# Attention scores from 32-row contractions on four row groups, without a stack, in a two-layer graph network

### What does this kernel compute?

```python
def _L0_gnn_ref(feature, graph, weight, wq, wk):
    output = einsum('bni,io->bno', feature, weight)
    q = einsum('bni,io->bno', feature, wq)
    k = einsum('bni,io->bno', feature, wk)
    alpha = einsum('bno,bmo->bnm', q, k)
    alpha = softmax(maximum(alpha, 0.0) * (graph != 0), axis=1)
    return einsum('bnm,bmo->bno', alpha, output)

def _L1_gnn_ref(x, mask, Wq, bq, Wk, bk, Wv, bv, Wo, bo):
    q = heads(x @ Wq + bq)            # 16 heads of 32
    k = heads(x @ Wk + bk)
    v = heads(x @ Wv + bv)
    scores = einsum('bhqd,bhkd->bhqk', q, k) / sqrt(32)
    scores = where(mask[:, None] == 0, -inf, scores)
    attn = softmax(scores, axis=-1)
    out = einsum('bhqk,bhkd->bhqd', attn, v).transpose(0, 2, 1, 3).reshape(b, s, 512)
    return out @ Wo + bo

x = layernorm(x + _L0_gnn_ref(x, adj, ...))
x = layernorm(x + _L1_gnn_ref(x, adj, ...))
```

### Which lines change?

The stack and its DMAs go away. The step S now makes all 16 heads of an image: for each of the four 128-feature tiles t and each of the three HI/LO terms, four matmuls with 32 rows each, one on each row group r of the array, which add into s_bank[r] (four score banks instead of two). What VectorE did in S is now a step of its own, sm, one for each bank, and a quad of heads is now heads r, r+4, r+8, r+12. q and k are double buffered in SBUF. To make room in PSUM, the front banks are three instead of four, and fin uses them too. There are four P buffers instead of two and six buffers of masked scores instead of four; the halves of x and of y have tiles of their own instead of sharing one. PASS is a new order.

```diff
-SM_BUFS = 4
-P_BUFS = 2
+SM_BUFS = 6
+P_BUFS = 4
-STACK_DMAS = 3 * 4
 PASS = [
...
 ]
-FRONT_JOBS = ("t", "alpha", "z", "g", "q", "k", "v")
+FRONT_JOBS = ("t", "alpha", "z", "g", "q", "k", "v", "fin")
-        parts = sb("parts", [P, GB, 2, D], F16)
+        x_p = sb("x_p", [P, GB, 2, D], F16)
+        y_p = sb("y_p", [P, GB, 2, D], F16)
-        qk = sb("qk", [P, 2, 2, KT, TOK], F16)
+        qk = sb("qk", [P, 2, 2, 2, KT, TOK], F16)
-        q_st = sb("q_st", [3 * DH, 4, KT, TOK], F16)
-        k_st = sb("k_st", [3 * DH, 4, KT, TOK], F16)
-        fbank = [ps(f"front{i}") for i in range(4)]
-        s_bank = [ps(f"s_bank{i}") for i in range(2)]
-        pv_bank, fin_bank = (ps(n) for n in ("pv_bank", "fin_bank"))
+        fbank = [ps(f"front{i}") for i in range(3)]
+        s_bank = [ps(f"s_bank{i}") for i in range(4)]
+        pv_bank = ps("pv_bank")
...
-                elif what in ("stack_q", "stack_k"):
-                    n = int(what == "stack_k")
-                    dst, split_as = ((q_st, (HI, LO, HI)), (k_st, (HI, HI, LO)))[n]
-                    if k == 0:
-                        sp.wait_ge(f_free, jobs_done(g, "qk"[n], KT - 1))
-                        wait(sp, s_full, count(g, STEPS, 0))
-                    for row, part in enumerate(split_as):
-                        sp.dma_start(dst[row * DH:(row + 1) * DH, k, :, :],
-                                     qk[k * DH:(k + 1) * DH, n, part, :, :]).then_inc(stacked[n], 16)
...
                 elif what == "S":
-                    n, quad = divmod(k, QUADS)
-                    if k == 0:
-                        for loaded in stacked:
-                            pe.wait_ge(loaded, count(g, STACK_DMAS * 16, STACK_DMAS * 16))
-                    wait(pe, sm_ready, count(g, STEPS, k - 1))
-                    for h in range(4):
-                        mm = pe.matmul(s_bank[k % 2][:, h * P:(h + 1) * P], q_st[:, h, quad, n * P:(n + 1) * P],
-                                       k_st[:, h, quad, n * P:(n + 1) * P], start=True, stop=True)
+                    if k == 0:
+                        for projected in ("q", "k"):
+                            pe.wait_ge(f_free, jobs_done(g, projected, KT - 1))
+                    wait(pe, sm_ready, count(g, STEPS, 4 * k))
+                    tok = slice(k * P, (k + 1) * P)
+                    for t in range(KT):
+                        for n, (a, b) in enumerate([(HI, HI), (HI, LO), (LO, HI)]):
+                            for r in range(4):
+                                rows = slice(r * DH, (r + 1) * DH)
+                                mm = pe.matmul(s_bank[r][:, t * P:(t + 1) * P], qk[rows, g % 2, 0, a, t, tok],
+                                               qk[rows, g % 2, 1, b, t, tok], start=(n == 0), stop=(n == 2))
                     mm.then_inc(s_full, 1)
...
                 elif what == "fin":
                     pe.wait_ge(oT_turned, count(g, 16 * GB, 16 * (k + 1)))
-                    wait(pe, z_ready, count(g, GB, k))
+                    bank = bank_for()
                     for t in range(KT):
-                        mm = split_product(fin_bank[:, :], lambda p: oT[:, p, t, :], lambda p: W_O[:, p, t, :], t, KT)
-                    mm.then_inc(fin_full, 1)
+                        mm = split_product(bank[:, :], lambda p: oT[:, p, t, :], lambda p: W_O[:, p, t, :], t, KT)
+                    mm.then_inc(f_full, 1)
...
-                elif what == "S":
+                elif what == "sm":
                     n, quad = divmod(k, QUADS)
...
-                    dve.wait_ge(s_full, count(g, STEPS, k + 1))
+                    dve.wait_ge(s_full, count(g, GB, n + 1))
```

More of the change, by code:

```diff
@@ L53 @@
 MASKED = 1.0e30
-SM_BUFS = 4
-P_BUFS = 2
+SM_BUFS = 6
+P_BUFS = 4
 PT_BUFS = 4
-STACK_DMAS = 3 * 4
 PASS = [
-    ("xT", 1, 0), ("P", 10, 2), ("exp", 11, 2), ("pT", 11, 2), ("o", 1, 2), ("x_parts", 1, 0), ("P", 11, 2), ("PV", 6, 2),
-    ("o_parts", 1, 2), ("q", 2, 1), ("PV", 7, 2), ("xT", 2, 0), ("x_parts", 2, 0), ("q", 3, 1), ("oT", 1, 2), ("xT", 3, 0),
-    ("S", 14, 2), ("stack_q", 0, 1), ("exp", 12, 2), ("P", 12, 2), ("exp", 13, 2), ("x_parts", 3, 0), ("stack_q", 1, 1),
[18 rows of a table removed]
-    ("exp", 10, 1), ("x_parts", 0, -1),
[21 rows of a table added]
 ]
-FRONT_JOBS = ("t", "alpha", "z", "g", "q", "k", "v")
+FRONT_JOBS = ("t", "alpha", "z", "g", "q", "k", "v", "fin")
 HI_JOBS = ("t", "z", "q", "k", "v")
@@ L213, in graph_layers @@
         mask_ready = sem("mask_ready")
-        stacked = [sem("stacked_q"), sem("stacked_k")]
         yb_ready = sem("yb_ready")
@@ L228, in graph_layers @@
         oT_turned = sem("oT_turned")
-        fin_full = sem("fin_full")
-        z_ready = sem("z_ready")
         bn1 = sem("bn1")
@@ L258, in front_bank @@
             return fbank[job_at[(*job, g)] % len(fbank)]
-        def yT_read(g):
-            return max(jobs_done(g, what, KT - 1) for what in ("q", "k", "v"))
         def raw(words):
@@ L269, in graph_layers @@
         raw_k0 = yb[:, :, :]
-        raw_w = [raw(parts[:, :, :, :].rearrange("p a b c -> p (a b c)")), raw(v_p[:, :, :, :].rearrange("p a b c -> p (a b c)")),
+        raw_w = [raw(x_p[:, :, :, :].rearrange("p a b c -> p (a b c)")), raw(v_p[:, :, :, :].rearrange("p a b c -> p (a b c)")),
                  raw(yT[:, :, :, :, :].rearrange("p a b c d -> p (a b c d)")), raw(bT[:, :, :, :].rearrange("p a b c -> p (a b c)"))]
-        raw_o = sm[:, :, :, :].rearrange("p a b c -> p a (b c)")
+        raw_o = sm[:, 0:4, :, :].rearrange("p a b c -> p a (b c)")
         raw_w.append(raw_o)
-        q0T = raw(qk[:, 0, :, :, :].rearrange("p a b c -> p (a b c)"))
-        k0T = raw(qk[:, 1, :, :, :].rearrange("p a b c -> p (a b c)"))
+        q0T = raw(qk[:, 0, 0, :, :, :].rearrange("p a b c -> p (a b c)"))
+        k0T = raw(qk[:, 0, 1, :, :, :].rearrange("p a b c -> p (a b c)"))
         split = [W_0, W_Q, W_K, W_V, W_O]
-        setup_bank = fbank + s_bank + [pv_bank, fin_bank]
+        setup_bank = fbank + s_bank + [pv_bank]
         bv_all = o_sb[:, :].rearrange("p (t n) -> p t n", t=KT)
@@ L303, in step @@
                     sp.dma_start_transpose(xT[:, k, :, :, :].rearrange("p a t n -> p (a t) n"),
-                                           parts[:, k, :, :].rearrange("p a d -> p (a d)")).then_inc(xT_turned, 16)
+                                           x_p[:, k, :, :].rearrange("p a d -> p (a d)")).then_inc(xT_turned, 16)
                 elif what == "adjT":
@@ L310, in step @@
                     if k == 0 and g:
-                        sp.wait_ge(f_full, yT_read(g - 1))
+                        for reader in ("q", "k", "v"):
+                            sp.wait_ge(f_full, jobs_done(g - 1, reader, KT - 1))
                     sp.dma_start_transpose(yT[:, k, :, :, :].rearrange("p a t n -> p (a t) n"),
-                                           parts[:, k, :, :].rearrange("p a d -> p (a d)")).then_inc(yT_turned, 16)
-                elif what in ("stack_q", "stack_k"):
-                    n = int(what == "stack_k")
-                    dst, split_as = ((q_st, (HI, LO, HI)), (k_st, (HI, HI, LO)))[n]
-                    if k == 0:
-                        sp.wait_ge(f_free, jobs_done(g, "qk"[n], KT - 1))
-                        wait(sp, s_full, count(g, STEPS, 0))
-                    for row, part in enumerate(split_as):
-                        sp.dma_start(dst[row * DH:(row + 1) * DH, k, :, :],
-                                     qk[k * DH:(k + 1) * DH, n, part, :, :]).then_inc(stacked[n], 16)
+                                           y_p[:, k, :, :].rearrange("p a d -> p (a d)")).then_inc(yT_turned, 16)
                 elif what == "pT":
@@ L326, in step @@
                     sp.dma_start_transpose(pT[:, k % PT_BUFS, :, :, :].rearrange("p a h n -> p (a h) n"),
-                                           p_p[:, k % P_BUFS, :, :].rearrange("p a m -> p (a m)")).then_inc(pT_turned[k % PT_BUFS], 16)
+                                           p_p[:, count(g, STEPS, k) % P_BUFS, :, :].rearrange("p a m -> p (a m)")).then_inc(pT_turned[k % PT_BUFS], 16)
                 elif what == "oT":
                     sp.wait_ge(olo_ready, count(g, GB, k + 1))
-                    wait(sp, fin_full, count(g, GB, k))
+                    if k:
+                        sp.wait_ge(f_full, jobs_done(g, "fin", k - 1))
+                    elif g:
+                        sp.wait_ge(f_full, jobs_done(g - 1, "fin", GB - 1))
                     sp.dma_start_transpose(oT[:, :, :, :].rearrange("p a t n -> p (a t) n"),
@@ L400, in step @@
                     for n in range(GB):
-                        mm = split_product(bank[:, n * P:(n + 1) * P], lambda p: parts[:, n, p, k * P:(k + 1) * P], lambda p: p0[:, p, n, :], 0, 1)
+                        mm = split_product(bank[:, n * P:(n + 1) * P], lambda p: x_p[:, n, p, k * P:(k + 1) * P], lambda p: p0[:, p, n, :], 0, 1)
                     mm.then_inc(f_full, 1)
@@ L441, in step @@
```

(50 more changed lines are left out.)

### What did one profiled run look like?

How to read it: one execution, slowest core, us unless ns; L and a number is a source line. 1 busy time by engine, 2 the same in 40 slices (tenths; PEclk the granted TensorE clock), 3 DMA queues, 4 the chain that set the end, 5 groups by cost and what they waited for, 6 DMA issues and landing times.

```text
span 2858.6 us, 58570 instructions
## 1 busy us (share of the span) xinstructions
PE 2594.3 (91%) x20552; PEld 1391.8 (49%) x20552; DVE 2208.1 (77%) x4052; ACT 1965.3 (69%) x6286; POOL 818.9 (29%) x1416
## 2 busy tenths in 40 slices
PE   6899999999999989899999999999999999989985
PEld 3444555544555544455444545444545444445542
DVE  4478877778888778877778877778877778877786
ACT  3367766767767667766767767767766667766776
POOL 0123332123333123322223332223332233331232
PEclk9999999999999999999999999999999999999997
DMA  4487777877777777667787777787767776667765
GB/s 142 97 158 150 146 151 146 163 162 155 147 155 144 158 157 151 143 140 150 164 162 147 149 144 153 163 165 144 152 142 151 163 159 142 152 140 157 162 138 110
DMA packets 1059926, 426.77 MB, mean 149 GB/s; under 512 B 982192, under 2 KB 998576, under 8 KB 1059632
## 3 DMA queue, kind: packets, MB, share of 16 engines
q1 hardware_dynamic: 1059632, 423.03, 71.8%
HBM read 49.55 MB, written 33.55 MB: 29 GB/s over the span
## 4 chain that ended last, share of the span: by engine, by line
DVE 23%; SPq 17%; ACT 16%; POOL 12%; DMA 11%; PE 11%; issue 10%; ACTq 0%; DVEq 0%; POOLq 0%
SPq L321 12%; ACT e L525 7%; DMA pT<-p_p 7%; PE front L346 6%; DVE sm L646 4%; DVE p_p L546 4%; DMA adjT<-adj 3%; DVE bT L546 3%; PE fin_bank L346 3%; POOL ln L696 3%; SPq L326 3%; POOL ln L693 2%; POOL parts L702 2%; ACT y_sb L501 2%; DVE v_p L546 1%
## 5 line engine op out<-in xcount | busy, mean ns | idle before, releaser
L525 ACT ACTIVATE e<-sm,nmax 128x128 f32<-128x128 f32 x2048 | 790.1, 388 | 22.1 <-DVE nmax L650 21.4
L546 DVE SCALAR_TENSOR_TENSOR p_p<-e,p_p 128x512 f16<-128x512 f32 x512 | 392.3, 766 | 234.4 <-ACT p_p L533 233.8
L705 POOL TENSOR_TENSOR o_p<-o_sb,o_p 128x512 f16<-128x512 f32 x128 | 150.9, 1179 | 1474.1 <-ACT o_p L538 1474.1
L533 ACT ACTIVATE p_p<-e 128x512 f16<-128x512 f32 x512 | 319.7, 624 | 320.2 <-DMA pT<-p_p 314.5
L346 PE MATMUL fin_bank<-W_O,oT 128*128 128x512 f16 x1536 | 428.2, 438 | 12.4 <-DMA oT<-o_p 12.4
L525 ACT ACTIVATION_READ_ACCUMULATOR e<-sm,nmax 128x1 f32 x2048 | 385.2, 188 | 0.0
L650 DVE TENSOR_REDUCE nmax<-sm 128x4 f32<-128x512 f32 x512 | 351.3, 686 | 17.7
L346 PE MATMUL front<-xT,W_A 128*128 128x512 f16 x1536 | 346.7, 381 | 19.9 <-DMA xT<-parts 12.4
L346 PE MATMUL front<-yT,W_Q 128*128 128x512 f16 x1536 | 349.4, 381 | 9.4 <-DMA yT<-parts 9.4
L346 PE MATMUL front<-W,bT 128*128 128x512 f16 x1536 | 351.7, 379 | 2.9 <-DVE bT L546 2.9
L346 PE MATMUL front<-W_V,yT 128*128 128x512 f16 x1536 | 353.3, 379 | 0.0
(11 more groups left out here) (86 smaller groups left out, 3477.6 us busy)
## 6 DMA issues: line engine op xcount, KB each, us to landing
q_st<-qk SPq DMA_DIRECT2D x384, 128.0 KB, 2.5
k_st<-qk SPq DMA_DIRECT2D x384, 128.0 KB, 2.5
x_sb<-in_x SPq DMA_DIRECT2D x128, 256.0 KB, 3.5
out_x<-z_sb SPq DMA_DIRECT2D x128, 256.0 KB, 2.5
adj_i<-in_adj SPq DMA_DIRECT2D x32, 256.0 KB, 5.2
pT<-p_p SPq DMA_TRANSPOSE x512, 3.2
xT<-parts SPq DMA_TRANSPOSE x128, 2.8
yT<-parts SPq DMA_TRANSPOSE x128, 2.8
```

The costliest lines, as they stand in the source:

```text
L525: act.activation(e1[:, k % 2, h, :], sm[:, k % SM_BUFS, h, :], ACT.Exp, bias=nmax[:, k % SM_BUFS, h:h + 1], accum_out=esum[:, n % 2, head: ...
L533: act.activation(p_p[:, k % P_BUFS, HI, :], e1[:, k % 2, :, :].rearrange("p h m -> p (h m)"), ACT.Copy, scale=P1_SCALE).then_inc(phi_ready, 1)
L546: return dve.scalar_tensor_tensor(out=dst, in0=src, scalar=scale, in1=hi, op0=ALU.mult, op1=ALU.subtract)
L705: pool.tensor_tensor(o_p[:, LO, :], o_sb[:, :], o_p[:, HI, :], ALU.subtract).then_inc(olo_ready, 1)
```

### How fast was the old version?

| | before |
|---|---|
| median of 3 runs | 2856.49 us (2853.31 to 2862.83) |
| the profiled execution: its time, its span | 2860.47 us, 2858.6 us |
| granted TensorE clock, mean | 0.953 |
| PE (matmul) busy | 2594.3 us, 91% |
| PEld (weight load) busy | 1391.8 us, 49%, 20552 loads |
| DVE (VectorE) busy | 2208.1 us, 77% |
| ACT (ScalarE) busy | 1965.3 us, 69% |
| POOL (GpSimd) busy | 818.9 us, 29% |
| DMA queue, share of 16 engines | 71.8%, 423.03 MB |
| stack transfers q_st, k_st | 384 + 384, 128 KB each |
| SPq L321 (stack issues) on the chain that ended last | 12% |

### Did it help?

Change in run time: -6.3%.

The changed kernel takes 2678.75 us (2675.7 to 2681.88, 4 runs) against 2858.99 us (4 runs) for the kernel before: a ratio of 0.9371, 95% interval 0.9349 to 0.9394. Its profiled span is 2674.5 us against 2858.6.

What follows compares the result with a forecast made beforehand. TensorE sets the pace: 85.2 + 1.3 (scores) - 3 (bank waits) - 2.2 (clock) = 81.3 us per group, 2602 us for 32 groups, plus 131 us less about 30 us: 2700 us, range 2610 to 2800.

Steps and rivals of the forecast that it cites:

- The shorter end: After the last group: a shorter last pass takes about 30 us off the 131 us of start and end.
- The price of the score matmuls: TensorE's score matmuls: 48 x 25 ns = 1.2 us per image, 4.8 us per group, 1.3 us more than before.
- The rival of row groups that do not overlap: Score matmuls: 48 x 57 ns = 2.7 us per image, kernel 2890 us; chance of any slower result 0.11.
- The bank waits: TensorE waiting for VectorE at score banks: four full banks per image take most waits away, say 3 us per group.
- The P buffers: Four P buffers relax ScalarE's 314.5 us of waiting; this feeds the same gaps and is not added twice.
- The queue: The stack's 24 transfer issues per group leave the queue carrying P transposes; feeds the same gaps, not added twice.
- The clock: TensorE's granted clock: with fewer gaps it falls less, some 2.2 us per group of the 4% lost.
- the three front banks: Front banks in PSUM: three instead of four give a little back; no size given.

### Why was the prediction right, and which of its steps were wrong?

**The main cause.** The gain of 6.3% (2858.99 to 2678.75 us) rests on three parts together: the new order of steps, four P buffers instead of two, and four row groups that work at the same time. They keep TensorE fed: its share of the span rose from 91% to 94%, and its idle time fell from 264.3 to 172.7 us. Undone alone in the changed kernel, the order makes it 2914.99 us (+236), the P buffers 2925.12 us (+246), and the overlap of the row groups 2801.95 us (+123). Undoing either of the first two makes the kernel slower than before. The overlap is a condition more than a source of the gain, since with it the scores cost TensorE about what they cost before. The three sum to more than the gain of 180 us, so they depend on each other, and no share of the 180 us can be given to one of them. The runs show that the gain needs these parts and not that they are enough: the kernel before was tried neither with four P buffers alone nor with its stack in the new order, and the tiles of their own for x and y and the second buffer of q and k were never undone.

**The size and the side: right, in part by luck.** 2700 us with 2610 to 2800 was forecast, 2678.75 came. The forecast put one group of images at 81.3 us instead of 85.24; on average it is 80.1 us (2485.7 us, less the 4.2 us from the first to the last start within one group, over 31 groups). The shorter end was put at 30 us and measured 20.6. The luck is that two errors stand against each other: a score term 1.3 us per group too dear, and longer waits for transposes, 2.4 us per group, that were left out. That TensorE sets the pace fits the kernel after better than the one before: it held 11% of the chain that ended last before, and 70% after.

**The price of the score matmuls: mis-sized.** The prediction took 25 ns for each pair of weight load and matmul, 1.2 us per image, and so 1.3 us per group more than before. That spacing was read from matmuls on the whole array and bounds nothing here: four matmuls on four row groups start 2 to 5 ns apart, and an image takes 0.78 us, 16 ns a pair. That is 3.1 us per group where the kernel before took 3.5. Going over from the whole array to row groups costs another 0.10 us ahead of each step (twelve matmuls from 1502.77 us should end after 0.67 us, and the step starts at 1503.54), 0.4 us per group. The Trainium skill, "TensorEngine Tiling (Array Packing)", section "Key Properties", says that a change of tiling mode drains TensorE; the trace agrees, with this gap of 0.10 us. On the way back, inside the 0.78 us, 147 ns lie between the last start of a step and the next matmul's, where 56 ns are usual. Gap included, the scores cost about the 3.5 us per group of before, not 1.3 us more.

**The rival of row groups that do not overlap.** It was put at 2.7 us per image and 2890 us. With the matmuls of one row group after the other an image took 2.16 us and the kernel 2801.95 us, so even then it would have been faster than before.

**The bank waits: right size, wrong reason.** The prediction said that four banks instead of two would take away some 3 us per group. The PE's wait for VectorE at the score banks fell from 127.7 to 24.4 us, 3.2 us per group. But with four banks in the old order of steps it rose to 201.8 us. Four banks do not take the wait away without the order that puts other matmuls between an image's scores and the next.

**The P buffers: their part was misjudged.** The prediction named ScalarE's 314.5 us of waiting for P transposes, and said that it feeds the same gaps and is not added twice. That is a fair sum, but it hid a condition. With two P buffers in the otherwise changed kernel ScalarE waited 367.6 us, VectorE's P stood behind it for 367.0 us, the PE waited 140.1 us for VectorE to empty front banks, and the kernel took 2925.12 us. The new order needs the buffers.

**The queue: right only for the old order.** In the kernel before, leaving the stack's transfers out after the first group took 77 us off. In the changed kernel, 24 transfers per group of the same source rows and sizes, written to memory of the device and not needed by the scores, cost 4 us, within the scatter of the runs. The changed kernel has slack for what the queue delays.

**The clock: right in kind.** The prediction gave 2.2 us per group. Where the PE before idled for 3.3 us in one eighth of a group, the granted clock fell to 0.68 in the next; after, the eighths of a group read 1.00, and the mean rose from 0.953 to 0.981. Among the products that did not change, the busy time of W_O fell most, by 48.4 us, 1.5 us per group; how much the clock gave back in all was not taken apart.

**What was left out.** Waits of the PE for transposes grew from 31.0 to 108.2 us: oT from 12.4 to 54.0, pT from 9.2 to 28.0, yT from 9.4 to 26.2. The prediction looked for such a loss at the three front banks, where the new order shows none. These waits are slack as well as loss: with the score matmuls of one row group after the other they fell by 52.5 us in all (oT to 10.6, pT to 24.9, yT to 20.2), which is why 177 us more of matmul time cost only 123.

### What carries over to other kernels?

Where engines run in a fixed order, price a change by what it lets the order do: buffers that seem to serve an engine off the critical path can decide whether a denser order works at all. Undo each part alone before crediting one: here the order of steps and the P buffers, each undone alone, lose more than the whole gain, and the stack's transfers cost 77 us in the kernel before and nothing that could be measured in the changed one. The 48 contractions of 32 rows took 0.78 us where neighbours in the program go to different row groups and different banks, and 2.77 times as much where they share both; which of the two matters was not separated.

### What did the runs show of the hardware that was not expected?

Matmuls of 32 rows and 128 columns on four row groups start 2 to 5 ns apart, each with a weight load of its own; the next four start some 56 ns after the first, as the next single matmul of 128 columns on the whole array does. One row group and bank at a time, most starts are 55 to 57 ns apart. Going over from matmuls on the whole array to these leaves a gap of 0.10 us, and going back puts 147 ns instead of 56 between two starts.
